# Layer 2's bias added to the residual on VectorE, and layer 3's rows transposed before its edge sums, in a four-layer graph network

### Which function is being tuned?

```python
def _L2_gnn_ref(X, edge_index, edge_values, W, b):
    dst, src = edge_index[0], edge_index[1]
    msgs = edge_values[:, None] * X[src]
    AX = jax.ops.segment_sum(msgs, dst, num_segments=X.shape[0])
    return jnp.einsum('nd,od->no', AX, W) + b

def _L3_gnn_ref(x, edge_index, W, W_self):
    src, tgt = edge_index[0], edge_index[1]
    messages = jnp.take(x, src, axis=0) @ W
    aggr_out = jax.ops.segment_sum(messages, tgt, num_segments=x.shape[0])
    return aggr_out + x @ W_self

h = jnp.maximum(_layernorm(x), 0.0)
x = x + _L2_gnn_ref(h, edge_index, edge_weight, L2_gnn_W, L2_gnn_b)
h = jnp.maximum(_layernorm(x), 0.0)
x = x + _L3_gnn_ref(h, edge_index, L3_gnn_W, L3_gnn_W_self)
```

### Which lines change?

It has two parts. **The bias of layer 2**: `b2all` holds the bias on all 128 partitions, loaded by one DMA with a repeated source in place of the one-row `b2row`. DVE adds it to the whole of X, right after the layer norm of layer 2 has read X and the ramp is written, ahead of the first one-hots of the late builds. `scattered_out` keeps one product a window. **The rows of layer 3**: H is turned ahead of the edge sums instead of behind them. `transposes(4, ...)` is now H's, it waits for a new semaphore `s_rest` (DVE has read H for the last time) and stands ahead of PE's wait for `s_hsplit`; ACT's copies of it stand between the cast of the high part and the first `copy_nodes`. `H3T` lies over H itself, window by window, since R1 is in use by the three parts. In the tail only ACC is turned, as use 5.

```diff
-        b2row = sb("b2row", [1, F])
+        b2all = sb("b2all", [P, F])
...
-        H3T = r1[:, 0:NP]
+        H3T = hflat[:, 0:NP]
...
             step(v.tensor_copy(ramp2, iota[:, :].unsqueeze(2).broadcast_to([P, P, 2])))
+            step(tt(X[:, :, :], X[:, :, :], b2all[:, :].unsqueeze(1).broadcast_to([P, W, F]), ALU.add))
...
             step(tt(h_rem, H, H3[:, :, 0, :], ALU.subtract))
+            v.sem_inc(s_rest, 1)
             step(v.tensor_copy(H3[:, :, 1, :], h_rem))
...
-                    mm(o, HT[:, (w + j) * P:(w + j + 1) * P], WT[:, 2, :], stop=False)
-                    ins = mm(o, ones[0:1, :], b2row[:, :], start=False)
+                    ins = mm(o, HT[:, (w + j) * P:(w + j + 1) * P], WT[:, 2, :])
...
+            t.wait_ge(s_rest, 1)
+            transposes(4, lambda w: H[:, w, :])
             t.wait_ge(s_hsplit, 2)
...
-            transposes(4, lambda w: ACC[:, w, 0:F])
-            transposes(5, lambda w: H[:, w, :])
+            transposes(5, lambda w: ACC[:, w, 0:F])
...
-            act.dma_start(b2row[:, :], b2.rearrange("(a n) -> a n", a=1)).then_inc(s_w, 16)
+            act.dma_start(b2all[:, :], b2.rearrange("(a n) -> a n", a=1).broadcast_to([P, F])).then_inc(s_w, 16)
...
             activation(H3[:, :, 0, :], H, ACT.Copy).then_inc(s_hhi, 1)
+            copy_blocks(4, H3T)
             for b in range(NBK):
                 copy_nodes(1, b)
-            copy_blocks(4, HT)
-            copy_blocks(5, H3T)
+            copy_blocks(5, HT)
```

More of the change, by code:

```diff
@@ L371, in gnn_kernel @@
         s_hsplit = sem("rows_split")
+        s_rest = sem("last_rows_rest_written")
         s_hhi = sem("high_parts_written")
```

### What did one profiled run look like?

The page is one execution under the profiler, slowest core; times in us unless marked ns, Lnnn a source line. Parts: engine busy times, 40 slices in busy tenths (PEclk is TensorE's granted clock), DMA queues, the critical chain, the costliest instruction groups (busy, mean ns, idle before and its releaser), DMA issues.

```text
span 5552.8 us, 102659 instructions
## 1 busy us (share of the span) xinstructions
PE 4793.4 (86%) x38297; PEld 3481.8 (63%) x38297; DVE 3804.4 (69%) x6119; ACT 2157.5 (39%) x3962; POOL 2084.3 (38%) x2152
## 2 busy tenths in 40 slices
PE   1299999957998898888889889859999999699997
PEld 0276666726777777777777777625555554456665
DVE  4888888847777777777777777649999987410001
ACT  0166666634555555555555555522222210000001
POOL 4122210006777777777777777400000000001110
PEclk6599999978999999999999999979999999599998
DMA  7156665527888888888888788728888887156664
GB/s 218 61 180 212 212 205 198 171 99 189 221 212 216 217 216 211 216 218 218 214 212 214 207 214 218 208 100 291 302 290 298 298 295 306 57 172 206 205 205 119
DMA packets 1235747, 1154.86 MB, mean 208 GB/s; under 512 B 466831, under 2 KB 1148676, under 8 KB 1205876
## 3 DMA queue, kind: packets, MB, share of 16 engines
q1 hardware_dynamic: 779992, 802.55, 45.1%
q10 hardware_dynamic: 367775, 193.76, 12.3%
q0 software_dynamic: 87488, 151.98, 11.7%
HBM read 691.89 MB, written 468.81 MB: 209 GB/s over the span
## 4 chain that ended last, share of the span: by engine, by line
PE 48%; SPq 29%; DVE 10%; issue 5%; DMA 4%; POOL 3%; ACT 1%; DVEq 0%; POOLq 0%; ACTq 0%
PE psum L1383 46%; SPq L624 6%; SPq L627 5%; SPq L621 5%; SPq L505 4%; DVE R L856 4%; SPq L632 3%; DMA H<-local_dst_pairs 3%; SPq L483 2%; SPq L613 2%; DVE H L856 2%; DVE ACC L856 1%; SPq L606 1%; POOL R L784 1%; POOL G L833 1%
## 5 line engine op out<-in xcount | busy, mean ns | idle before, releaser
L1383 PE MATMUL psum<-R,HT 128*128 128x384 bf16 x6076 | 1084.6, 326 | 59.8 <-DVEq L1372 59.8
L1701 ACT ACTIVATE HT<-psum 98x512 f32<-98x512 f32 (+2 forms) x1527 | 979.8, 680 | 382.0 <-PE psum L1383 308.3
L1383 PE MATMUL psum<-R 128*128 128x98 bf16 (+3 forms) x6858 | 981.0, 281 | 70.3 <-DVE R L856 27.8
L1701 ACT ACTIVATE H<-psum 128x512 f32<-128x512 f32 (+1 forms) x752 | 448.9, 597 | 1494.6 <-PE psum L1605 797.5
L833 POOL DMA_INDIRECT G<-gather_table,cols_pc x908 | 866.9, 955 | 422.0 <-issue 271.9
L833 POOL DMA_INDIRECT H<-gather_table,cols_pc x896 | 856.7, 956 | 286.2 <-issue 265.9
L1383 PEld LDWEIGHTS psum<-R,HT 128*128 128x128 bf16 x6076 | 566.9, 97 | 383.6 <-DVEq L1372 60.1
L1383 PE MATMUL psum<-R,ACC 128*98 128x128 bf16 x10752 | 787.7, 222 | 0.0
L1383 PEld LDWEIGHTS psum<-R,ACC 128*98 128x98 bf16 x10752 | 750.8, 127 | 0.3
L1383 PEld LDWEIGHTS psum<-R 128*128 128x128 bf16 (+1 forms) x6858 | 568.0, 111 | 226.2 <-issue 36.9
L856 DVE TENSOR_TENSOR R<-ACC,G 128x2048 bf16<-128x2048 bf16 x592 | 620.6, 1097 | 118.1 <-PE psum L1383 113.3
(11 more groups left out here) (237 smaller groups left out, 5964.2 us busy)
## 6 DMA issues: line engine op xcount, KB each, us to landing
weighted_blocks<-HT ACTq DMA_DIRECT2D x224, 784.0 KB
adjacency_blocks<-HT SPq DMA_DIRECT2D x74, 1568.0 KB, 5.7
ACC<-weighted_blocks SPq DMA_DIRECT2D x37, 3136.0 KB, 11.3
R<-weighted_blocks SPq DMA_DIRECT2D x37, 3136.0 KB, 10.8
HT<-adjacency_blocks SPq DMA_DIRECT2D x50, 1568.0 KB, 6.6
H<-local_dst_pairs SPq DMA_DIRECT2D x113, 512.0 KB
weighted_blocks<-H SPq DMA_DIRECT2D x72, 784.0 KB
R<-attr_parts SPq DMA_DIRECT2D x451, 99.0 KB
```

The lines of the kernel that those rows point to most:

```text
L1383: return nc.tensor.matmul(o, lhs_t, rhs, start=start, stop=stop)
L1701: return nc.scalar.activation(o, a, f, **kw)
```

### How fast was the old version?

| what | value |
|---|---|
| median of 3 runs | 5549.42 us (5527.61, 5549.42, 5551.05) |
| the profiled execution | 5554.38 us |
| its span, first to last instruction | 5552.8 us |
| mean granted clock of PE | 0.935 of 2.4 GHz |
| busy: PE, PEld, DVE, ACT, POOL | 4793.4, 3481.8, 3804.4, 2157.5, 2084.3 us |
| DMA | 1154.86 MB, 208 GB/s on the mean |

### What did the forecast say?

The prediction saw 48% of the span on PE and 29% on SP's queue, with layer 2's output products on the path. Gains of 57.6 (bias products) and 8.8 (turns), 66.4 us, took 5549.4 to 5483.0 us, range 5460 to 5507.

### Did it help?

Run time went down by 1.2%.

The changed kernel takes 5475.4 us in the median of three runs (5470.7 to 5480.5), against 5549.4 before: a ratio of 0.9878, 95% interval 0.9853 to 0.9904, so 53 to 82 us less. The forecast of 5483.0 and its range of 5460 to 5507 hold it. The profiled execution took 5470.7 us, its span is 5469.1 us, 83.7 under the one before.

A forecast was written before the change was run, and what follows sets the result against it.

The forecast's parts named there:

- The bias products: Layer 2's output products: without 49 bias products the stage takes 11.8 us instead of 69.45, a gain of 57.6 us.
- a ring of two blocks: Layer 2's products: two alternating banks need 1.74 us for two blocks, under 2 x 0.90, so PE sets the pace.
- Rival 1: Layer 2's products: the clock falls anyway, stage 22 us, gain 56 us in all, time 5493.5 us; chance 0.09.
- rival 2: Layer 2's products: today's 0.72 us step stays, only the count halves, stage 35 us, time 5506.5 us; chance 0.03.
- The add on VectorE: Ahead of layer 2's sends: a 6.7 us add hides in 8.08 us of DVE idle time; cost 0, bound 0 to 2.
- The turns: H's turns leave the tail, gaining 8.8 us; ahead of the edge sums they end 3.0 us early within 13.4 us.
- the start of the edge sums: First ten aggregates, run at the low clock: PE warm earlier might help; taken as 0, with 1.5 us gain as bound.
- The load: Bias load at the start, to 128 partitions instead of one: 0, with 1 us either way.
- rivals 3 and 4: Layer 2 or edge sums start late, gain 50 to 60 us, chance 0.03; late one-hots wait, 5591 us, chance 0.01.
- The sum: Whole kernel: 57.6 + 0 + 8.8 + 0 + 0 = 66.4 us gained.

The follow-up runs named there:

- e3: Kernel before, its 98 products kept, but each bias product on 128 rows (tile of 1/128): layer 2's products took 22.62 us at clock 1.00, against 69.45 at 0.52.
- e12: Changed kernel with three PSUM banks in turn instead of two for layer 2's output products: stage 11.90 us instead of 12.66.
- e5: Kernel before with each bias product on 32 rows (tile of 1/32): layer 2's products took 69.74 us at clock 0.51, against 69.45 at 0.52.
- e7: Changed kernel with the bias add on VectorE made twice: table's store to first output product 1040.7 us, against 1035.4 in the changed kernel.
- e8: Changed kernel with H's turns let go one VectorE operation later: first aggregate 62.4 us behind the last add instead of 59.6.
- e1: Changed kernel with the turns of H back in the tail, so only the bias edit: ratio 0.9916 to the kernel before.

### Why was the prediction right, step by step?

- **The bias products** (57.6 us forecast, 56.8 measured). The mechanism was right: e3 shows that rows and clock were the price. (Why few rows bring the clock down is not shown.) One term was mis-sized: I took 0.15 us of hand-over for a ring of two blocks, so that PE would set the pace. In the changed kernel two blocks take 1.94 us (4724.46 to 4726.40), that is 0.35 us over 0.90 + 0.69; the ring sets the pace, at 0.97 us a block, and e12 removes exactly this. Rival 1 (the clock falls all the same, 22 us) and rival 2 (35 us) are refuted by a window at 1.00. e3 and e5 differ only in the rows of the bias product and the share that it multiplies by; PE was busy 98% and 99.5% of their stages, at a clock of 1.00 and of 0.51. The Trainium skill (TensorE: Matmul & The Clock Gate, "HAM oscillation") ascribes a falling clock to idle gaps of TensorE; e5, the busier of the two as far as modelled ends can say, does not agree. The prediction drew its rival 1 from that rule, but by it alone neither stage, old or new, should have fallen to 0.50.
- **The add on VectorE** (0 forecast, 0 to 2 as bounds; 0.4 to 0.5 measured). VectorE kept 1.79 us of idle time, a little over the forecast of 1.4. The cost is the one that the bound named: POOL's first issue took 1.51 us instead of 0.94, since the one-hots now run beside it. ("SP's and POOL's queues are not touched" in the prediction holds for what is queued there, not for how long an issue takes.) The Trainium skill's rule on two SBUF inputs (SBUF — State Buffer, "Who interferes with whom") gave the direction, and about 1 us; e7's 5.08 us beside a long add agrees with it.
- **The turns** (8.8 forecast, 9.5 measured in the tail). They ended 3.3 us before they were needed, forecast 3.0. The set that was moved had taken 8.8 us, as forecast. The 0.7 us more is the clock of the turns that stay: 0.85 over 9.67 us, where it was 0.74 over 10.45. That is luck: the same turns took 10.5 us in e8 and 9.7 in e1, which has them as the kernel before does. I had 0 for the start of the edge sums, with a gain of up to 1.5; 612.0 became 613.1 us, but e1, without early turns, has 613.1 too, so that microsecond is not the turns'.
- **The load** and **rivals 3 and 4**: nothing seen. The edge sums start 59.6 us behind the last add, 59.5 before. The late one-hots did not slip (sends 1022.6 us), and e7 shows that a lag is paid once even when it is 5 us.
- **The sum**: 66.4 forecast, 66.3 in the rest. That they meet within 0.1 us is luck: 0.8 too much for the products and 0.4 of cost for the add stand against 0.7 from the clock of the turns, and the sends' 1.3 against the edge sums' -1.1. The median came out 7.6 us lower still, which is the attention's spread, for which the range had 22 us.

### What carries over to other kernels?

A product that only adds a constant row can cost far more than its columns: if it uses fewer rows of the array than its neighbours it breaks the pace of both and can bring down the clock for the whole stage, as it did here with 1 and with 32 rows. Look for stages where PE is busy nearly all the time at a granted clock of 0.5, and compare the step between starts with a stage of the same shape. Add such a bias elsewhere, ahead of time, in an engine's wait; if it must stay on TensorE, spread it over all 128 rows (e3: 46.8 of the 56.8 us). Moved work should be laid under a wait whose length the timeline shows; where other edits move the same wait, count them together.

### What did the runs show of the hardware?

- The step between two f32 products of 128 columns is 0.224 us when both use 128 rows and 0.42 us when one of them uses 1 or 32, at 2.4 GHz; 0.72 at 1.2 GHz.
- TensorE's granted clock fell to 1.2 GHz, 2 to 3 us into the stage, with PE busy over 99% of it by the profile, when half the products had 1 or 32 rows, or when a one-row product of 512 columns stood ahead of every four; with 128 rows it stayed at 2.4 GHz for 22.6 us. In the attention's products, a third of them on 11 rows, it was 2.4 GHz over 35.7 us.
- It rose again within a stretch that held nothing but f32 transposes: in e8's turns of H, PE busy without a gap at 0.50 up to 4816.5, and 1.00 from 4818 on.
- An indirect DMA's issue on GpSimd took 0.94 us with VectorE idle, 1.51 beside VectorE operations of about 1 us with two inputs in SBUF, and 5.08 beside one of 6.69 us, ending 0.8 us behind it.
